# Expert rows in a compact table, gathered by token with adding indirect DMAs, in place of a scatter by token and final sums

### What does this kernel compute?

```python
def _L0_ffn_ref(x, norm_scale, gate_w, gate_b, w1, b1, w2, b2):
    t = _rmsnorm(x, norm_scale)
    g = t @ gate_w.T + gate_b
    tf, gf = t.reshape(-1, H), g.reshape(-1, E)          # 4096 tokens, H = 128, E = 32
    vals, idx = jax.lax.top_k(gf, K)                     # K = 4
    w = jax.nn.softmax(vals, axis=-1)
    combine = jnp.zeros((T, E)).at[jnp.arange(T)[:, None], idx].add(w)
    h1 = jnp.einsum('th,efh->tef', tf, w1) + b1
    h = _swiglu(h1)
    hw = h * combine[:, :, None]
    out = jnp.einsum('tef,ehf->th', hw, w2) + combine @ b2
    return x + out.reshape(B, S, H)

xn = _layernorm(x)
x = x + _L0_attn_ref(xn, ...) + _L0_ffn_ref(xn, ...)
```

### What does the change do?

Results are no longer scattered by token. The tiles run round by round: first the first tile of every expert that has one, then the second of every expert that has two, and so on. SyncE stores two tiles' results at a time, as they lie, to `ys`, a table of 160 x 128 rows, which is zeroed at the start. GpSimd gathers from it with 128 indirect DMAs of 128 rows that add into `xs`, four for each of the 32 token tiles, in 8 groups of 4 token tiles. Within a token tile each gather waits for the one before it. A group waits until as many tiles are stored as its 512 tokens need (`needed`): VectorE works this out from the experts' counts behind each half batch. The gathers' addresses (`back`) are made in four pieces (`place`) during the attention of the last batch. ScalarE's queue loads all rows (13 of 20 before), SyncE's all weights, both 14 tiles ahead. The read back and the final sums are gone; each group of `xs` is stored when its gathers have landed. A slot row is one word shorter.

```diff
-ROW = D + 2
-DEST, WEIGHT = D, D + 1
-NOWHERE = 1 << 20
+ROW = D + 1
+WEIGHT = D
 DUMMY = E * CAP
 WCOLS = 3 * D + 2
-ACT_SLOTS = range(2, 15)
...
-    parts = nc.dram_tensor("parts", [TOKENS * K, D], F32).ap()
-    plan_dram = nc.dram_tensor("plan", [2 * P, 2], I32).ap()
+    ys = nc.dram_tensor("ys", [SLOT_TILES * P, D], F32).ap()
+    plan_dram = nc.dram_tensor("plan", [2 * P, PLAN_COLS], I32).ap()
...
+            sp.wait_ge(pool_const, PAD_READY)
+            clear_v = ys.rearrange("(p n t) d -> p n (t d)", p=P, t=4)
+            for n in range(0, SLOT_TILES // 4, 10):
+                sp.dma_start(clear_v[:, n:n + 10, :], zeros[:].unsqueeze(1).broadcast_to([P, 10, 4 * D])).then_inc(cleared, 16)
...
             sp.wait_ge(padded, 16 * (E + 1))
+            sp.sem_inc(tiles_done, U)
+            expert_reg = [sp.alloc_register(f"expert_reg{n}") for n in range(U)]
+
+            def load_weights(u, r):
+                sp.dma_start(wx[:, u, :], experts[bass.ds(sp.snap(r, min_val=0, max_val=E - 1), 1), :, :]
                              .rearrange("a p n -> (a p) n")).then_inc(weights_in[u], 16)
 
-            def load_rows(u):
-                sp.dma_start(xg[:, u, :], slots[bass.ds(sp.snap(plan_reg[2 * u + 1], min_val=0, max_val=DUMMY), P), :])\
-                  .then_inc(rows_in[u], 16)
-
-            load_plan(0)
-            for u in range(EARLY):
-                load_weights(u)
-            for g in range(2):
-                sp.wait_ge(scattered[g], 16 * HALF * BATCHES)
-            for u in range(U):
-                load_rows(u)
-                if EARLY <= u + 4 < U:
-                    load_weights(u + 4)
-            with sp.Fori(1, SLOT_TILES // U) as it:
-                load_plan(it * (2 * U))
-                for u in range(U):
-                    sp.wait_ge(returned[u], 16 * it)
-                    if u not in ACT_SLOTS:
-                        load_rows(u)
-                    load_weights(u)
-            for u in range(U):
-                sp.wait_ge(returned[u], 16 * (SLOT_TILES // U))
-            parts_v = parts.rearrange("(i p k) d -> p i (k d)", p=P, k=K)
-            for q in range(TILES // CH):
-                if q >= LB:
-                    sp.wait_ge(summed, 3 * (q - LB) + 1)
-                sp.dma_start(yl[:, q % LB].rearrange("p i k d -> p i (k d)"),
-                             parts_v[:, q * CH:(q + 1) * CH, :]).then_inc(sum_in[q % LB], 16)
+            ys_v = ys.rearrange("(t p) d -> p t d", p=P)
+
+            def keep(it, u):
+                sp.dma_start(ys_v[:, bass.ds(it * U + u, PAIR), :], ye[:, u:u + PAIR, :]).then_inc(kept[u // PAIR], 16)
+
+            sp.reg_load(expert_reg[0:PRE], plan_row[0:1, 0:PLAN_COLS * PRE:PLAN_COLS])
+            for u in range(PRE):
+                load_weights(u, expert_reg[u])
+            sp.wait_ge(cleared, 16 * 4)
+
+            def pair(it, u, loads):
+                sp.wait_ge(y_done, it * U + u + PAIR + U)
+                keep(it, u)
+                for h in range(u, u + PAIR):
+                    if loads is None or h + PRE < loads:
+                        load_weights((h + PRE) % U, expert_reg[h])
+
+            def landed(it, u):
+                sp.wait_ge(kept[u // PAIR], 16 * it + 16)
+                sp.sem_inc(tiles_done, PAIR)
+
+            with sp.Fori(0, SLOT_TILES // U - 1) as it:
+                sp.reg_load(expert_reg, plan_row[0:1, bass.ds(it * (PLAN_COLS * U) + PLAN_COLS * PRE, U, PLAN_COLS)])
+                for u in range(0, U, PAIR):
+                    pair(it, u, None)
+                    if u >= SEEN_LAG:
+                        landed(it, u - SEEN_LAG)
+                for u in range(U - SEEN_LAG, U, PAIR):
+                    landed(it, u)
+            last = SLOT_TILES - U
+            sp.reg_load(expert_reg[0:U - PRE], plan_row[0:1, PLAN_COLS * (last + PRE):PLAN_COLS * SLOT_TILES:PLAN_COLS])
+            for u in range(0, U, PAIR):
+                pair(SLOT_TILES // U - 1, u, U)
+                if u >= SEEN_LAG:
+                    landed(SLOT_TILES // U - 1, u - SEEN_LAG)
+            for u in range(U - SEEN_LAG, U, PAIR):
+                landed(SLOT_TILES // U - 1, u)
+
+            out_v = out.rearrange("(i p) d -> p i d", p=P)
+            for q in range(TILES // GT):
+                for t in range(GT * q, GT * q + GT):
+                    sp.wait_ge(added[t], 16 * K)
+                sp.dma_start(out_v[:, GT * q:GT * q + GT, :], xs[:, GT * q:GT * q + GT, :]).then_inc(stored, 16)
+            sp.wait_ge(stored, 16 * (TILES // GT))
...
-            with pool.Fori(0, SLOT_TILES // U) as it:
-                for u in range(U):
-                    upto(pool, y_done, it * U + u + 1)
-                    pool.sem_inc(pool_go, 1)
-                    pool.indirect_dma_start(parts, bass.IndirectOffsetOnAxis(xg[:, u, DEST:DEST + 1].bitcast(U32), 0),
-                                            ye[:, u, :], None, bounds_check=part_limit, oob_is_err=False)\
-                        .then_inc(returned[u], 16)
+
+            upto(pool, acc_done, BT * BATCHES)
+            pool.wait_ge(planned, PLAN)
+            for q in range(TILES // GT):
+                pool.wait_ge(placed, q // 2 + 1)
+                pool.wait_ge(tiles_done, pool.value_load(needed[0:1, q:q + 1], min_val=U, max_val=U + SLOT_TILES))
+                pool.sem_inc(pool_go, 1)
+                for k in range(K):
+                    for t in range(GT * q, GT * q + GT):
+                        if k:
+                            pool.wait_ge(added[t], 16 * k)
+                        pool.indirect_dma_start(xs[:, t, :], None, ys,
+                                                bass.IndirectOffsetOnAxis(back[:, K * t + k:K * t + k + 1], 0),
+                                                compute_op=ALU.add).then_inc(added[t], 16)
...
+            def load_rows(u, r):
+                act.dma_start(xg[:, u, :], slots[bass.ds(act.snap(r, min_val=0, max_val=DUMMY), P), :])\
+                   .then_inc(rows_in[u], 16)
+
+            act.reg_load(at_reg[0:PRE], plan_row[0:1, 1:PLAN_COLS * PRE:PLAN_COLS])
+            for u in range(PRE):
+                load_rows(u, at_reg[u])
             for u in range(-AHEAD, 0):
                 step(0, u)
-
-            act.wait_ge(plan_back, 16)
-            at_reg = [act.alloc_register(f"at_reg{n}") for n in range(len(ACT_SLOTS))]
-            plan_v = plan_row[:, 0:2 * SLOT_TILES].rearrange("a (t m) -> a t m", m=2 * U)
             with act.Fori(0, SLOT_TILES // U - 1) as it:
-                act.reg_load(at_reg, plan_v[0:1, bass.ds(it + 1, 1), 2 * ACT_SLOTS[0] + 1:2 * ACT_SLOTS[-1] + 2:2 * ACT_SLOTS.step]
-                             .rearrange("a b n -> a (b n)"))
+                act.reg_load(at_reg, plan_row[0:1, bass.ds(it * (PLAN_COLS * U) + PLAN_COLS * PRE + 1, U, PLAN_COLS)])
                 for u in range(U):
+                    act.wait_ge(tiles_done, it * U + u + 1)
                     step(it, u)
-                    if u - LAG in ACT_SLOTS:
-                        w = u - LAG
-                        act.wait_ge(returned[w], 16 * it + 16)
-                        at = act.snap(at_reg[ACT_SLOTS.index(w)], min_val=0, max_val=DUMMY)
-                        act.dma_start(xg[:, w, :], slots[bass.ds(at, P), :]).then_inc(rows_in[w], 16)
+                    act.wait_ge(y_done, it * U + u - (U - PRE) + 1 + U)
+                    load_rows((u + PRE) % U, at_reg[u])
...
-            out_v = out.rearrange("(i p) d -> p i d", p=P)
-            for q in range(TILES // CH):
-                act.wait_ge(summed, 3 * q + 3)
-                act.dma_start(out_v[:, q * CH:(q + 1) * CH, :], xs[:, q * CH:(q + 1) * CH, :]).then_inc(stored, 16)
-            act.wait_ge(stored, 16 * (TILES // CH))
...
+                dve.tensor_copy(cum[0:1, bass.ds(2 * r, 2), :], rank_ps_v[0:1, 0:BT:BT // 2, :]).then_inc(route, 1)
...
+            def place_step(ins, n):
+                ins.then_inc(placing, 1)
+                dve.wait_ge(placing, n)
+
+            def place(b):
+
+                cols = slice(b * SPREAD, (b + 1) * SPREAD)
+                if b == 0:
+                    upto(dve, route, ROUTE * (BATCHES - 1) + KEPT_AT)
+                    place_step(dve.tensor_copy(rank_i[:], rank_all[:]), 1)
+                    place_step(dve.tensor_scalar(round_i[:], rank_i[:], 7, None, ALU.logical_shift_right), 2)
+                    place_step(dve.tensor_copy(round_all[:], round_i[:]), 3)
+                place_step(dve.tensor_tensor(before[:], bcast(iota_e[:].unsqueeze(1), [P, SPREAD, E]),
+                                             bcast(e_all[:, cols].unsqueeze(2), [P, SPREAD, E]), ALU.is_lt), 6 * b + 4)
+                place_step(dve.tensor_tensor(before[:], before[:],
+                                             bcast(round_all[:, cols].unsqueeze(2), [P, SPREAD, E]), ALU.add), 6 * b + 5)
+                place_step(dve.tensor_tensor(before[:], before[:],
```

(193 more changed lines are left out.)

9 lines of the change are left out of this document (removed).

### What does the profiler show before the change?

One profiled execution on the slowest core, in us unless ns is written; L12 is line 12 of the kernel. 1 busy time (PEld: TensorE's weight loads), 2 busy tenths in 40 slices (PEclk: granted clock), 3 DMA queues, 4 the chain that ended last, 5 costly groups with the idle time before them and its releaser, 6 DMA issues.

```text
span 462.3 us, 10214 instructions
## 1 busy us (share of the span) xinstructions
PE 330.7 (72%) x2117; PEld 270.5 (59%) x2117; DVE 286.3 (62%) x1159; ACT 230.3 (50%) x715; POOL 286.0 (62%) x312
## 2 busy tenths in 40 slices
PE   3977987998698799408869788695877869990000
PEld 2636874785488478307758577674757757780000
DVE  6788383676269642305858667485765748790497
ACT  0444654784367464105747566474655647781000
POOL 3007777777777775742777767676776767777000
PEclk9895899999899999757998989799997979996555
DMA  6101111111111186657797979788797987840697
GB/s 181 28 0 42 53 53 53 52 52 52 53 52 53 53 148 137 182 169 197 207 277 219 290 198 275 218 230 239 206 259 200 271 243 216 257 129 0 254 394 260
DMA packets 74409, 74.57 MB, mean 161 GB/s; under 512 B 12458, under 2 KB 66136, under 8 KB 74388
## 3 DMA queue, kind: packets, MB, share of 16 engines
q1 hardware_dynamic: 47716, 49.23, 38.2%
q0 software_dynamic: 9216, 16.94, 10.9%
q10 hardware_dynamic: 17456, 8.16, 6.5%
HBM read 53.07 MB, written 23.30 MB: 165 GB/s over the span
## 4 chain that ended last, share of the span: by engine, by line
POOL 26%; issue 19%; PE 17%; DMA 14%; DVE 11%; ACTq 7%; ACT 5%; POOLq 1%; DVEq 0%; SPq 0%
POOL slots L367 22%; DMA parts<-ye,xg 11%; PE big L588 5%; PE mid L596 4%; ACTq L786 4%; PE big L589 3%; POOL parts L374 3%; DVE ya L1158 2%; ACTq L794 2%; ACT xgT L759 2%; PE o_ps_t L557 2%; PE big L581 2%; DVE yb L1160 2%; DVE xs L1163 2%; DMA slots<-pay,pos 1%
## 5 line engine op out<-in xcount | busy, mean ns | idle before, releaser
L374 POOL DMA_INDIRECT parts<-ye,xg x160 | 156.3, 977 | 68.9 <-issue 39.1
L367 POOL DMA_INDIRECT slots<-pay,pos x128 | 125.9, 983 | 72.2 <-issue 41.4
L588 PE MATMUL big<-xgT,wx 128*128 128x128 f32 x320 | 75.7, 321 | 37.0 <-ACT xgT L759 34.5
L770 ACT ACTIVATE ye<-mid,xg 128x128 f32<-128x128 f32 x160 | 58.8, 368 | 77.0 <-PE mid L596 35.8
L588 PEld LDWEIGHTS big<-xgT,wx 128*128 128x128 f32 x320 | 52.9, 207 | 47.9 <-issue 25.7
L596 PE MATMUL mid<-wx,hw 128*128 128x128 f32 x320 | 74.3, 316 | 1.9 <-DVE hw L1124 0.8
L759 ACT ACTIVATE xgT<-big,bias_s 128x128 f32<-128x128 f32 x160 | 57.8, 361 | 19.5 <-PE big L581 19.4
L589 PE MATMUL big<-xgT,wx 128*128 128x128 f32 x320 | 66.8, 293 | 0.0
L1124 DVE SCALAR_TENSOR_TENSOR hw<-hl,sl 128x128 f32<-128x128 f32 x160 | 45.8, 286 | 30.4 <-ACT sl L765 29.4
L596 PEld LDWEIGHTS mid<-wx,hw 128*128 128x128 f32 x320 | 51.6, 202 | 14.7 <-DVE hw L1124 9.5
L581 PE MATMUL big<-ident,xg 128*128 128x128 f32 x160 | 46.5, 291 | 14.6 <-DMA xg<-slots 14.6
(11 more groups left out here) (151 smaller groups left out, 427.1 us busy)
## 6 DMA issues: line engine op xcount, KB each, us to landing
wx<-experts SPq DMA_DIRECT2D x160, 193.0 KB
yl<-parts SPq DMA_DIRECT2D x16, 512.0 KB, 11.0
xg<-slots ACTq DMA_DIRECT2D x91, 65.0 KB
xg<-slots SPq DMA_DIRECT2D x69, 65.0 KB
parts<-ye,xg POOLq DMA_INDIRECT x160, 3.2
slots<-pad_rows SPq DMA_DIRECT2D x33, 65.0 KB
xs<-x SPq DMA_DIRECT2D x4, 512.0 KB, 4.8
slots<-pay,pos POOLq DMA_INDIRECT x128, 2.3
```

The lines of the kernel that those rows point to most:

```text
L367: pool.indirect_dma_start(slots, bass.IndirectOffsetOnAxis(pos[:, n:n + 1], 0), pay[:, n, :], None, bounds_check=slot_limit, oob_is_err=Fa ...
L374: pool.indirect_dma_start(parts, bass.IndirectOffsetOnAxis(xg[:, u, DEST:DEST + 1].bitcast(U32), 0), ye[:, u, :], None, bounds_check=part_ ...
L588: pe.matmul(big[:, u % 2, 512:512 + P], wx[:, u, 0:D], xgT[:, u % 2, :], start=True, stop=True)
L770: act.activation(ye[:, u, :], mid[:, u % 2, 0:D], ACT.Copy, scale=xg[:, u, WEIGHT:WEIGHT + 1])\
```

### How fast was the old version?

| | |
|---|---|
| time, median of 3 | 465.43 us (463.82 to 469.24) |
| span of the profiled execution | 462.3 us |
| busy: PE, DVE, ACT, POOL | 330.7, 286.3, 230.3, 286.0 us |
| scatter to `slots` (POOL) | 128 indirect DMAs, the last issue at 201.1 us |
| scatter to `parts` (POOL) | 160 indirect DMAs, first at 215.0, last at 427.6 us |
| read back, sums and store | from 429.8 us to the end |

### Did it help?

Change in run time: +22.6%.

The changed kernel took 572.63 us (median of 4 runs, 571.13 to 573.40) beside 466.13 us for the kernel before (median of 4; the 465.43 us above are of three of them): 1.226 times as long, 95% interval 1.220 to 1.232. The profiled execution spans 569.0 us, 106.7 us more than before.

The account below looks back on a forecast made before the run. GpSimd's gathers were to set the end: first result at 218 us, plus 108 to tile 90, stored at 331, seven groups in 143 to 474, some 7 for landing and store, 481 at worst; it took 471, range 447 to 490.

Parts of the forecast that it names:

- the price of a gather: GpSimd's 128 added gathers: 1.28 us each, 20.4 us for a group of 16, 163 us for all.
- the pace of the tiles: Tile loop without the scatter to `parts`: 1.2 us per tile, where GpSimd had issued one per 1.33 us.
- the moment of the first result: Start of the tile loop: rows land at 204.7 us, first result at about 218, 3 us more for 14 loads on ScalarE's queue.
- Slower: The outcome that the changed kernel takes longer than the kernel before: chance 0.48, beside 0.36 for faster and 0.16 for same.
- the sum: Whole kernel: first result, tiles to group 1, store, seven groups of gathers, last landing and store; 481 us at worst.
- how many tiles the groups need: Gathers' waits for stored tiles: group 0 about 62 tiles, group 1 about 90, group 2 about 107, from uneven experts.
- the pacemaker: Tile loop before the change: GpSimd sets the pace, its 160 scatters needing 205 of 213 us.
- the next limits: Tile loop behind GpSimd: matmuls busy 80.3 us of 100 and DMA engines 83%, that is 1.07 and 1.11 us per tile.
- idle time: Last batch's attention: VectorE's new steps were to fit mostly into the idle time there.
- The second group was forecast for 331 us: Group 1's start: tile 90 ready at 218 + 108 = 326 us and stored at 331.

### Why was the prediction wrong?

It was wrong: 471 us forecast, in a range of 447 to 490, and 572.6 us measured. The outline held: groups of gathers wait for the tiles they need, and from the second group on GpSimd alone sets the end. Three steps failed: the price of a gather, the pace of the tiles and the moment of the first result. Slower had the largest chance (0.48), but the sum lay only 1% above the kernel before, so that the direction came true is in part luck.

**The main cause of the slowdown** is that the change puts 128 adding indirect DMAs on GpSimd, at 1.85 us from one start to the next, in a chain that cannot begin before 62 tiles are stored at 320.9 us. The chain takes 128 x 1.85 = 237 us; with a wait of 4.6 us in it and some 7 us for the last landing and store the kernel ends at 569 us, 130 us after the last tile's result at 439.0 us. Before, the scatter ran beside the tiles, and reading back, summing and storing took only the 32.5 us behind it. Both halves of the cause were measured. With the add alone taken out of the gathers the kernel took 514.3 us, 58 us less. With the gathers reading a table that was ready, so that they could start at 220.7 us, it took 467.3 us, 105 us less. Taken singly, neither makes it faster than the 466.1 us of before; both together were not tried.

**Failed: an adding gather priced as a plain scatter.** The sum took 1.28 us for each gather, from the scatters' rows. Those rows are of DMAs that copy. Measured: 1.548 us busy and 1.85 us apart. That is the largest miss: 7 groups of 16 gathers, each 0.57 us dearer, make 64 us. What makes it dear is the add, not the gather: without the add the gathers took 0.946 us, and the scatter of the kernel before, made an adding one, went from 0.977 to 1.554 us and the kernel to 550.7 us. The Trainium skill, DMA: Bandwidth & Descriptors, section SWDGE vs HWDGE vs iDMA, says that accumulating DMAs can only be issued from GpSimd, which computes their descriptors in software; the runs agree in that the add's price shows in GpSimd's busy time. The packets of one such DMA rose from 32 to 144 with the same bytes; that they are why GpSimd takes longer was not tested.

**Right: how many tiles the groups need.** From the spread of the gate's bias the prediction took 62, 90 and 107 tiles for the first three groups of 512 tokens. Counted from the routing of these inputs they are 62, 88 and 105, and the first group waited 109 us for its 62. Right, too, was that GpSimd alone sets the end from the second group on; after that group's start at 355.1 us no gather waited longer than the usual 0.3 us.

**Failed: 1.2 us per tile once the scatter is gone.** The prediction took GpSimd for the pacemaker and the next limits at 1.07 to 1.11 us, from busy times. The pace was 1.31 us per tile (1.28 before). What held it is a stop at each turn of 20 tiles, when two engines fetch numbers into registers: ScalarE 20 addresses, 4.5 us in which it does nothing else (13 in 2.9 us before), and SyncE 20 experts' numbers, in a stop of 8 us, of which 3.9 us remain without the fetch. The chain of waits of the changed kernel shows ScalarE's load once per turn (start, length):

```profile
253.10 4.55 ACTq L846
...
279.61 4.65 ACTq L846
...
306.40 4.50 ACTq L846
```

With ScalarE's load taken out of the loop the kernel took 567.8 us, with both taken out 551.6 us and, until the gathers began, turns of 20.7 us, 1.04 us per tile. So the bound from the engines' busy time was about right, but it was not the one that ended last. The Trainium skill, Runtime: NRT & Kernel Launch, section Instruction fetch mechanics, has register loads at about 200 ns for each register; the trace roughly agrees, 4.5 us for 20 being 225 ns each.

**Failed: the first result at 218 us.** It came at 231.3. The prediction allowed 3 us behind the first scatter of results in the kernel before, at 215.0 us. From first result to first result it was 17.5 us (213.8 to 231.3), in three parts.

- The last rows landed 8.3 us later: the last scatter to `slots` was issued at 210.7 instead of 202.4 us (the 201.1 us in the table of before belong to the scatter ahead of it). GpSimd's pause behind the first scatter of the last half batch makes 4 us of this, 7.6 us instead of 3.65, and its cause is open. Slower scatters make another 4 us: the 128 took 129.9 us of GpSimd's time instead of 125.9. The slowest ran beside VectorE steps of 1.2 us, and three of these are first steps of the address blocks: 1.62, 1.45 and 1.93 us instead of 0.97. With three of the four blocks left out, every scatter of that half batch took 0.97 or 0.98 us. The longer plan cost GpSimd no wait: it put the last half batch's positions at 167.7 instead of 161.0 us, but GpSimd came to them at 182.2 us without having been idle.
- ScalarE then fetched 14 addresses (3.2 us) and issued 14 loads (6.9 us, 0.5 us each) before its first tile, so that 10.5 us lie between the last landing and its first copy, where SyncE's loads had made it 2.7.
- Between first copy and first result ScalarE also made its first load of 20 registers, where it had been 13: 1.3 us more.

```profile
213.20 3.16 ACTq L840
...
216.54 6.93 ACTq L837 DMA_DIRECT2D xg<-slots  x14
```

VectorE's address steps did not fit into idle time either: attention's last addition to `xs` came at 221.2 instead of 192.8 us, and ScalarE's last copy of attention started at 213.1 us, no earlier than the last rows landed (213.0). With three of the four blocks left out these came at 209.5, 206.1 and 208.2 us, and the first result at 226.4. But the kernel then still took 569.5 us, 3 us less, which is not clear of the noise.

**The difference, added up.** The second group was forecast for 331 us and began at 355.1: 13 us from the first result, 7.5 us from the tiles' pace (115.5 us for tiles 1 to 88 instead of 108), 3.3 us from store to report (8.3 instead of 5). With the 64 us of the add that makes 88 us over the sum, which had come to 481, and gives the measured span of 569; settling on 471 below it hid another 10.

### What carries over to other kernels?

Price an indirect DMA by rows of the same kind: one that adds cost GpSimd 1.55 us where one that copies cost 0.98, so an addition moved into the DMA is paid for in GpSimd's time. When a chain on one engine is to overlap a loop, multiply out what it costs alone first (here 237 us) and add the moment at which its first input is ready: if that sum (here 558 us) is beyond the old end, no overlap saves it. When a pacemaker is taken out of a loop, look for the stops per turn (register loads, waits for the last store) on every issuing engine, not only for the next busiest engine.

### What did the runs show of the hardware?

- The add on an indirect DMA of 128 rows of 512 bytes raised GpSimd's time from 0.95-0.98 to 1.55 us and the packets from 32 to 144, for a gather into SBUF and for a scatter into HBM alike. The price hardly depended on what else was moving: 1.53 to 1.68 us beside the tile loop, 1.54 us after every other engine had ended.
- A register load of 20 words stopped ScalarE's queue for 4.5 us, one of 13 for 2.9 us: 0.225 us for each register. Taking out one of two such stops (ScalarE's) that fall into the same moment gained 5 us, taking out both 21 us.
- A plain scatter that started while VectorE ran a step of 1.2 us (a comparison of 128 x 1024 elements) took 1.45 to 1.93 us of GpSimd's time instead of 0.97, three times in the last half batch. Where no scatter started beside such a step, with three of the four blocks left out, all of that half batch took 0.97 or 0.98 us.
